# Token shifts without copies: transposes that read the residual sum at two token offsets, and a shifted input written by the last addition of a layer

### What does this kernel compute?

```python
def shift_token(t):
    t1, t2 = jnp.split(t, 2, axis=-1)
    t2 = jnp.pad(t2, ((0, 0), (1, 0), (0, 0)))[:, :-1]
    return jnp.concatenate([t1, t2], axis=-1)

def _layer(x, wqkv, qs, ksc, wo, lg, lb, w1, b1, w2, b2):
    h = shift_token(x)
    qkv = h @ wqkv
    q, k, v = jnp.split(qkv, 3, axis=-1)
    ...
    q = l2norm(q) * qs
    k = l2norm(k) * ksc
    q, k = rotary_xpos(q, k)
    o = local_attention(q, k, v)
    o = o.transpose(0, 2, 1, 3).reshape(b, n, INNER)
    x = x + o @ wo
    h = shift_token(x)
    mu = h.mean(-1, keepdims=True)
    var = h.var(-1, keepdims=True)
    h = (h - mu) / jnp.sqrt(var + 1e-05) * lg + lb
    h = h @ w1 + b1
    a, g = jnp.split(h, 2, axis=-1)
    h = a * jax.nn.gelu(g, approximate=False)
    x = x + h @ w2 + b2
    return x
```

### What does the change do?

The buffer `fT` and its two copies go. `x1` gets a zero column ahead of each sequence, and step N reads it directly: for each tile of 128 tokens two products with `x1` as the stationary operand and 64 columns of the identity as the moving one, the first at the token's own offset for channels 0 to 63, the second one token earlier for channels 64 to 127 (four 128x64 products in place of two 128x128 transposes).

The two `hT` copies go for all but the first two blocks. In step y VectorE does the addition three times: half of the channels into `hT`, the other half into `hT` one token later, and then the whole into `xi_all`. The wait for the projections that read `hT` moves with them. ScalarE gets a step w, one small Gelu on a constant, ahead of the first gelu (in `lb` behind the store of the normed input, in `ld` ahead of it). The step orders of all engines in `lb` are new, and in `ld` those of ScalarE and VectorE lose and gain the steps named. In the new order of `lb`, D0.1, P0.0 and D0.2 stand at the end of a round and not at the head of the next.

```diff
@@ -47,19 +47,19 @@
 ORDER = {
     "lb": {
         "pe": """
-            D0.1'' P0.0' D0.2'' P0.1' V0.0' Q0.0 R1.0' Q0.1 R1.1' V0.1' R1.2' R1.3' Q0.2 O0.0' S1.0' Q0.3
-            S1.1' O0.1' Q0.4 W0.0' P1.0' P1.1' V1.0' Q0.5 V1.1' O1.0' Q1.0 O1.1' R0.0 W1.0' Q1.1 N0.0' R0.1 Q1.2
-            R0.2 R0.3 Q1.3 B0.0' S0.0 F0.0' S0.1 F0.1' F0.2' D0.0' Q1.4 Q1.5""",
+            P0.1' V0.0' R1.0' Q0.0 Q0.1 R1.1' V0.1' R1.2' R1.3' Q0.2 S1.0' O0.0' O0.1' S1.1' Q0.3 W0.0' P1.0'
+            Q0.4 V1.0' P1.1' Q0.5 V1.1' Q1.0 O1.0' O1.1' R0.0 W1.0' Q1.1 N0.0' R0.1 Q1.2 R0.2 R0.3 Q1.3 B0.0'
+            S0.0 F0.0' F0.1' S0.1 F0.2' Q1.4 D0.0' D0.1' Q1.5 P0.0 D0.2'""",
         "act": """
-            g0.1'' g0.2'' e0.0' e0.1' v1.0' p0.0' h0.0 p0.1' v1.1' q0.0 r1.0' q0.1 r1.1' r1.2' r1.3' q0.2
-            o0.0' o0.1' q0.3 e1.0' e1.1' p1.0' p1.1' v0.0 v0.1 o1.0' q1.0 o1.1' x0.0' q1.1 r0.0 r0.1 q1.2 r0.2
-            r0.3 q1.3 n0.0' g0.0'""",
+            e0.1' p0.0' v1.0' p0.1' v1.1' r1.0' q0.0 r1.1' q0.1 r1.2' r1.3' q0.2 o0.0' o0.1' q0.3 e1.0' p1.0'
+            e1.1' p1.1' v0.0 q1.0 o1.0' o1.1' v0.1 q1.1 r0.0 r0.1 q1.2 r0.2 r0.3 q1.3 n0.0' w0.0 g0.0' g0.1'
+            g0.2' e0.0""",
         "dve": """
-            y0.0'' h0.0 n0.0' n0.1' r0.0 n0.2' n0.3' r0.1 r0.2 m1.0' m1.1' r0.3 n1.0' n1.1' n1.2' n1.3' r1.0
-            x0.0' l0.0' r1.1 k0.0' r1.2 r1.3 e0.0' m0.0 m0.1 e0.1' e0.2'""",
+            n0.0' n0.1' r0.0 n0.2' n0.3' r0.1 r0.2 m1.0' m1.1' r0.3 n1.0' n1.1' n1.2' n1.3' r1.0 x0.0' l0.0'
+            r1.1 k0.0' r1.2 r1.3 e0.0' e0.1' m0.0 e0.2' m0.1 y0.0'""",
         "pool": """
-            m0.1' a0.3' t0.0' m0.2' m0.3' s0.0'' a1.0' a1.1' a1.2' i1.0' a1.3' m1.0' m1.1' m1.2' m1.3' a0.0
-            a0.1 a0.2 i0.0 m0.0""",
+            i1.0' m1.0' a1.3' m1.1' t0.0' m1.2' m1.3' a0.0 a0.1 a0.2 i0.0 m0.0 m0.1 a0.3 m0.2 m0.3 s0.0' a1.0
+            a1.1 a1.2""",
     },
     "ld": {
         "pe": """
@@ -67,11 +67,11 @@
             O0.0''' V1.1''' Q1.0'' O1.0''' W0.0''' W1.0''' Q1.1'' N0.0''' R0.0'' R0.1'' Q1.2'' S0.0'' B0.0'''
             S0.1'' F0.0''' F0.1''' F0.2''' D0.0''' D0.1''' D0.2''' R1.0''""",
         "act": """
-            h0.0'' r1.0''' q0.0'' p0.0''' r1.1''' e0.1''' p0.1''' e1.0''' q0.1'' e1.1''' p1.0''' p1.1''' o0.0'''
-            q1.0'' o1.0''' v0.0'' x0.0''' q1.1'' r0.0'' r0.1'' n0.0''' g0.0''' v1.0'' g0.1''' g0.2''' e0.0''""",
+            r1.0''' q0.0'' p0.0''' r1.1''' e0.1''' p0.1''' e1.0''' q0.1'' e1.1''' p1.0''' p1.1''' o0.0''' q1.0''
+            o1.0''' v0.0'' q1.1'' r0.0'' r0.1'' w0.0''' n0.0''' g0.0''' v1.0'' g0.1''' g0.2''' e0.0''""",
         "dve": """
             m0.1''' r0.0'' n0.0''' m1.0''' m1.1''' n0.1''' r0.1'' n1.0''' n1.1''' r1.0'' x0.0''' l0.0''' k0.0'''
-            r1.1'' e0.0''' m0.0'' e0.1''' e0.2''' y0.0''' h0.0'""",
+            r1.1'' e0.0''' m0.0'' e0.1''' e0.2''' y0.0'''""",
         "pool": """
             a1.0''' i1.0''' m1.0''' a1.1''' m1.1''' a0.0'' t0.0 i0.0'' a0.1'' m0.0'' m0.1'' s0.0'''""",
     },
@@ -109,8 +109,6 @@
         self.w_rows = sem(f"{tag}_w_rows")
         self.tables = sem(f"{tag}_tables")
         self.h_top = sem(f"{tag}_h_top")
-        self.h_top2 = sem(f"{tag}_h_top2")
-        self.h_bot2 = sem(f"{tag}_h_bot2")
         self.h_bot = sem(f"{tag}_h_bot")
         self.xi_ready = sem(f"{tag}_xi_ready")
         self.x1_ready = sem(f"{tag}_x1_ready")
@@ -261,9 +259,8 @@
         x_all = sb("x_all", [P, B * S])
         xi_all = sb("xi_all", [P, B * S])
         xT = sb("xT", [P, B * S])
-        x1 = sb("x1", [P, B * S])
+        x1 = sb("x1", [P, B, 1 + S])
         hT = sb("hT", [P, B, PAD + S])
-        fT = sb("fT", [P, B, 1 + S])
         xnT = sb("xnT", [P, B * S])
         xin = sb("xin", [P, T, P])
         ln_h = sb("ln_h", [P, T, P])
@@ -532,7 +529,7 @@
             link = Chain(pool, s.pool_step)
             link(pool.memset(minus_half[:], -0.5))
             pool.memset(hT[:], 0.0).then_inc(s.zeroed, 1)
-            pool.memset(fT[:], 0.0).then_inc(s.zeroed, 1)
+            pool.memset(x1[:, :, 0:1], 0.0).then_inc(s.zeroed, 1)
             pool.memset(kT[:, :, :, 0:PAD], 0.0).then_inc(s.zeroed, 1)
             link(pool.memset(rcs[:, 3 * BS:7 * BS + P], 0.0))
             for i in range(A_SUB):
@@ -681,11 +678,8 @@
                 QK = c.QK
 
 
-                def shift(n, _):
-                    if n >= B:
-                        act.wait_ge(c.xi_ready, n - B + 1)
-                        act.wait_ge(c.proj_full, (n - B + 1) * TS * c.J)
-                    copy(hT[64:P, n % B, PAD + 1:PAD + S], seq(xi_all, n)[64:P, 0:S - 1]).then_inc(c.h_bot, 1)
+                def first_shift(n):
+                    copy(hT[64:P, n, PAD + 1:PAD + S], seq(xi_all, n)[64:P, 0:S - 1]).then_inc(c.h_bot, 1)
 
 
                 def squares(u, t, j):
@@ -752,16 +746,16 @@
                          turn[i % 2][:].rearrange("p (r t) -> p r t", t=P)).then_inc(c.oT_stored, 1)
 
 
-                def shift_ff(m, _):
-                    act.wait_ge(c.x1_ready, m + 1)
-                    copy(fT[64:P, m % B, 2:1 + S], seq(x1, m)[64:P, 0:S - 1]).then_inc(c.h_bot2, 1)
-
-
                 def normed_store(m, _):
                     act.wait_ge(*arrived(c.w_ff, m // B, 64))
                     act.wait_ge(c.ln_back, m + 1)
                     v = vec[:, (m // B) % 2]
                     act.activation(xnT[:, 0:S], acc[:, 0:S], ACT.Identity, bias=v[:, 1:2], scale=v[:, 0:1]).then_inc(c.xn_stored, 1)
+
+
+                def gelu_table(m, _):
+
+                    act.activation(act_first[:], minus_half[:], ACT.Gelu)
 
 
                 def gelu(m, i):
@@ -773,9 +767,11 @@
 
                 TILE_STEPS = {"q": squares, "v": v_store, "r": qk_store, "e": exp, "p": pT_store_32 if c.W == QB else pT_store,
                               "o": oT_store}
-                BLOCK_STEPS = {"h": shift, "x": shift_ff, "n": normed_store, "g": gelu}
+                BLOCK_STEPS = {"w": gelu_table, "n": normed_store, "g": gelu}
 
                 act.wait_ge(s.x_ready, before)
+                for n in range(B):
+                    first_shift(n)
                 for n in range(c.N + c.LAG):
                     for kind, b, u, i in steps(c.order["act"], n, c.N):
                         if kind in TILE_STEPS:
@@ -931,18 +927,13 @@
 
             def layers(c, consts):
                 QK = 2 * c.NQ
+                for n in range(B):
+                    dve.tensor_scalar(hT[0:64, n, PAD:PAD + S], seq(xi_all, n)[0:64, :], 1.0, None, ALU.mult).then_inc(c.h_top, 1)
                 dve.wait_ge(consts, 32)
                 slots = 2 * QB if c.W == QB else P
                 for i in range(2):
                     link(dve.tensor_copy(mask[:, i, :].rearrange("p (h k) -> p h k", k=slots),
                                          maskf[:, i:i + 1, 0:slots].to_broadcast([P, CHUNK // slots, slots])))
-
-
-                def shift(n, _):
-                    if n >= B:
-                        dve.wait_ge(c.xi_ready, n - B + 1)
-                        dve.wait_ge(c.proj_full, (n - B + 1) * TS * c.J)
-                    dve.tensor_scalar(hT[0:64, n % B, PAD:PAD + S], seq(xi_all, n)[0:64, :], 1.0, None, ALU.mult).then_inc(c.h_top, 1)
 
 
                 def rotate(u, t, j):
@@ -1009,9 +1000,7 @@
 
                 def residual(m, _):
                     dve.wait_ge(c.wo_full, TS * (m + 1))
-                    dve.tensor_tensor(seq(x1, m), acc[:, 0:S], seq(xi_all, m), ALU.add).then_inc(c.x1_ready, 1)
-                    dve.wait_ge(c.x1_ready, m + 1)
-                    dve.tensor_scalar(fT[0:64, m % B, 1:1 + S], seq(x1, m)[0:64, :], 1.0, None, ALU.mult).then_inc(c.h_top2, 1)
+                    dve.tensor_tensor(x1[:, m % B, 1:1 + S], acc[:, 0:S], seq(xi_all, m), ALU.add).then_inc(c.x1_ready, 1)
 
 
                 def ln_stats(m, _):
@@ -1041,11 +1030,20 @@
 
                 def xi_store(m, _):
                     dve.wait_ge(c.w2_full, m + 1)
-                    dve.scalar_tensor_tensor(seq(xi_all, m), acc[:, 0:S], vec[:, (m // B) % 2, 2:3], seq(x1, m),
+                    dve.wait_ge(c.x1_ready, m + 1)
+                    b2 = vec[:, (m // B) % 2, 2:3]
+
+                    if m + B < c.N:
+                        dve.wait_ge(c.proj_full, (m + 1) * TS * c.J)
+                        dve.scalar_tensor_tensor(hT[0:64, m % B, PAD:PAD + S], acc[0:64, 0:S], b2[0:64], x1[0:64, m % B, 1:1 + S],
+                                                 ALU.add, ALU.add).then_inc(c.h_top, 1)
+                        dve.scalar_tensor_tensor(hT[64:P, m % B, PAD + 1:PAD + S], acc[64:P, 0:S - 1], b2[64:P],
+                                                 x1[64:P, m % B, 1:S], ALU.add, ALU.add).then_inc(c.h_bot, 1)
+                    dve.scalar_tensor_tensor(seq(xi_all, m), acc[:, 0:S], b2, x1[:, m % B, 1:1 + S],
                                              ALU.add, ALU.add).then_inc(c.xi_ready, 1)
 
```

(13 more changed lines are left out.)

### What did one profiled run look like?

The page is one execution under the profiler, slowest core; times in us unless marked ns, Lnnn a source line. Parts: engine busy times, 40 slices in busy tenths (PEclk is TensorE's granted clock), DMA queues, the critical chain, the costliest instruction groups (busy, mean ns, idle before and its releaser), DMA issues.

```text
span 739.6 us, 25065 instructions; the slowest of 8 cores (731.9 to 739.6 us)
## 1 busy us (share of the span) xinstructions
PE 666.5 (90%) x10342; PEld 473.4 (64%) x10342; DVE 506.3 (68%) x1067; ACT 405.5 (55%) x727; POOL 416.4 (56%) x767
## 2 busy tenths in 40 slices
PE   6998889999899989999999999998787978988986
PEld 4776546666666666666666666665767856655665
DVE  4675577878787878787878777775246555676752
ACT  2673265757575757565656666665246114566462
POOL 3001587767777777767767776775026037546530
PEclk9899999999999999999999999999899797999999
DMA  6300711121314131413232222111030030000000
GB/s 153 95 3 2 186 43 42 43 78 47 108 43 121 51 105 46 116 51 105 56 108 73 83 56 71 46 39 46 2 114 1 1 94 2 1 1 1 3 1 15
DMA packets 35217, 41.58 MB, mean 56 GB/s; under 512 B 6520, under 2 KB 19872, under 8 KB 35104
## 3 DMA queue, kind: packets, MB, share of 16 engines
q1 hardware_dynamic: 34672, 39.91, 19.6%
q10 hardware_dynamic: 432, 0.07, 0.1%
HBM read 22.13 MB, written 0.26 MB: 30 GB/s over the span
## 4 chain that ended last, share of the span: by engine, by line
PE 54%; DVE 19%; POOL 13%; issue 7%; ACT 5%; DMA 0%; DVEq 0%; POOLq 0%; ACTq 0%
PE proj L1155 14%; PE sc L1155 12%; PE acc L1155 6%; PE turn L1155 5%; PE turn L1306 4%; PE ops L1155 4%; DVE ssq L956 3%; POOL rcs L597 3%; POOL rcs L584 2%; DVE rcs L963 2%; DVE rcs L962 2%; PE turn L1228 2%; PE turn L1407 2%; DVE a_nmax L900 2%; PE turn L1356 2%
## 5 line engine op out<-in xcount | busy, mean ns | idle before, releaser
L1155 PE MATMUL proj<-wqkv,hT 128*128 128x512 f32 x336 | 178.3, 620 | 15.5 <-DVE rcs L963 8.5
L584 POOL TENSOR_TENSOR rcs<-rcs 128x512 f32<-128x512 f32 x112 | 141.8, 1271 | 64.2 <-DVE rcs L963 62.8
L597 POOL TENSOR_TENSOR rcs<-rcs,inv 128x512 f32<-128x512 f32 x112 | 115.3, 1053 | 1.6
L956 DVE TENSOR_REDUCE ssq<-region 128x8 f32<-128x512 f32 x112 | 75.7, 676 | 46.6 <-PE turn L1306 24.4
L696 ACT ACTIVATE region<-proj 128x512 f32<-128x512 f32 x112 | 66.9, 597 | 55.8 <-PE proj L1155 55.2
L962 DVE TENSOR_TENSOR rcs<-proj,rots 128x512 f32<-128x512 f32 x112 | 76.2, 680 | 0.0
L963 DVE TENSOR_TENSOR rcs<-proj,rots 128x512 f32<-128x512 f32 x112 | 76.1, 680 | 0.0
L1155 PEld LDWEIGHTS proj<-wqkv,hT 128*128 128x128 f32 x336 | 52.9, 191 | 34.1 <-issue 14.8
L638 ACT ACTIVATE oT<-turn 128x512 f32<-128x512 f32 x68 | 40.5, 596 | 57.3 <-PE turn L1407 54.6
L1306 PEld LDWEIGHTS turn<-ident,rcs 128*128 128x128 f32 x448 | 51.9, 142 | 27.6 <-issue 14.2
L1306 PE MATMUL turn<-ident,rcs 128*128 128x128 f32 x448 | 64.7, 277 | 4.6 <-POOL rcs L597 3.9
(11 more groups left out here) (207 smaller groups left out, 1388.5 us busy)
## 6 DMA issues: line engine op xcount, KB each, us to landing
v_win<-v_tile SPq DMA_DIRECT2D x96, 130.0 KB, 2.4
wqkv<-in_L0f_wqkv SPq DMA_DIRECT2D x36, 256.0 KB, 3.4
v_win<-v_tile SPq DMA_DIRECT2D x72, 65.0 KB, 2.1
wo<-in_L0f_wo SPq DMA_DIRECT2D x24, 128.0 KB, 3.9
w<-in_L0f_w SPq DMA_DIRECT2D x6, 341.0 KB
wqkv<-in_L1f_wqkv SPq DMA_DIRECT2D x6, 256.0 KB, 5.6
rows<-in_lb_rows SPq DMA_DIRECT2D x6, 128.0 KB, 4.3
w<-in_L0f_w SPq DMA_DIRECT2D x6, 128.0 KB
```

The lines of the kernel that those rows point to most:

```text
L584: pool.tensor_tensor(rc[k % 4], rc[k % 4], rs[k % 4], ALU.add).then_inc(c.summed, 1)
L597: pool.tensor_tensor(v, v, f, ALU.mult).then_inc(c.roped, 1)
L956: dve.tensor_reduce(ssq[:, u % 2, 8 * j:8 * j + 8], sq[k % 2].rearrange("p (h d) -> p h d", d=HD), AX_X, ALU.add).then_inc(c.sum_ready, 1)
L1155: return pe.matmul(o, l, r, start=start, stop=stop, skip_group_check=True)
```

### How long did it take before?

| | |
|---|---|
| median of 3 runs | 741.05 us (738.0 to 772.32) |
| the profiled execution's own time | 741.34 us |
| its span on the slowest core | 739.6 us (8 cores: 731.9 to 739.6) |
| TensorE (PE) busy | 666.5 us, 90% of the span |
| VectorE (DVE) busy | 506.3 us, 68% |
| ScalarE (ACT) busy | 405.5 us, 55% |
| GpSimd (POOL) busy | 416.4 us, 56% |
| chain that ended last, by engine | PE 54%, DVE 19%, POOL 13%, issue 7%, ACT 5% |

### Faster or slower?

Run time went down by 1.3%.

The changed kernel takes 729.79 us (median of 5 runs, 728.67 to 730.79) against 740.15 us; the ratio to the kernel before is 0.9869, 95% interval 0.985 to 0.9888. That is 1.3% faster, on the forecast side and inside the range of 727 to 745 us, but twice the 5 us that were forecast. Medians here are of all runs; ratios and their intervals leave out the slow runs, those in which one die ran at a lower clock, as the 772.32 us one of the kernel before.

The account below looks back on a forecast made before the run. TensorE was taken to pace the steady layers. The terms, 4 + 1 - 2 + 2.5 + 1 + 4 = 10.5 us, less about half for overlap, gave 5 us of gain: 736 us, range 727 to 745.

Parts of the forecast that it names:

- overlapping waits take back about half of the sum: Over the whole sum of 10.5 us: another wait takes back about half, leaving 5 us of gain.
- TensorE paces the steady blocks: Steady layers: TensorE sets the pace, busy 95.35 of 100 us at granted clock 1.00, VectorE 77.64, ScalarE 63.80.
- the products cost 0.1 us a block more than the transposes: Step N: four products, 0.13 us each, 0.53 against 0.42 us a block, an estimated 2 us more in all.
- taking the copies away saves at most 0.27 us a block ahead of the transposes and 0.1 ahead of the projections: TensorE's waits for fT and hT: at most 4.3 and 1.8 us over 16 blocks, entered as 4 and 1.
- the order recovers idle time, 4 us: First stage: reordering recovers a fifth of TensorE's some 20 us of idle time, 4 us; the weakest term.
- the copy on the open chains: Ends of both stages and four last blocks: fT copy of 0.42 us on the chain, some six places, 2.5 us.
- the early table load: Gelu table load of 1.24 us, at the end: loading earlier gives 0.2 us a block, 1 us in all.
- three additions in a row on VectorE: Next step's rotations and maxima start later; TensorE waits half a microsecond more in each of 12 blocks: 747 us.

### Why the prediction had the right side and half the size

The forecast was 5 us of gain, on the premise that TensorE paces the steady layers and that copies on other engines are worth only TensorE's waits. The kernel gained 10.4 us (740.15 to 729.79 us).

**The main cause, outright.** Over half of the gain, 5.0 us of the 8.9 by which the mean core got shorter, lies in ten steady blocks of the first six layers, 364.3 to 359.2 us. In the one profiled execution of each kernel it came in full only with both parts of the change, the new step order and the shift without copies. The new order alone made them 2.4 us shorter, the shift without copies alone 0.1 us, the two together 5.0. With only the transposes' copies put back into the changed kernel 2.0 us of it went, with only the copies of the projection's input 0.7. TensorE sets the pace there, and the copies had kept its weight loads waiting; taking them away was worth more than the dearer products that replace the transposes, but only in the new order. The second piece of the gain is the last block before the state-space layer, 36.3 to 34.1 us in the mean, 2.2 us; this counts more in the kernel's time, as the slowest core sets it: that core took 37.9 us there before, and the slowest core of the changed kernel 34.5.

**That overlapping waits take back about half of the sum: wrong, and the time was missed here.** The terms added up to 10.5 us before half was taken off; 10.4 came. No overlap of that size showed: the new order alone gave 6.5 us of kernel time, the shift without copies alone 4.9, both together 10.4 of the 11.4. That the undiscounted sum comes so near is luck, as its terms were wrong in both directions, by the paragraphs below, and it held nothing for the last block.

**That TensorE paces the steady blocks: borne out.** With the four products that turn the residual sum made twice, 1.0 us of work more a block, ten blocks took 9.3 us more and the idle time of TensorE stayed at 1.1 us a block. The later layer-norm statistics of that kernel were not separated from the added work. On its clock the trace is plain there: 1.00 of full, which is the 2.4 GHz level.

**That the products cost 0.1 us a block more than the transposes: wrong.** The prediction multiplied four products by 0.13 us. That is the share of one matmul instruction, and a float32 product here is two: 64 products in the kernel stand as 128 instructions of 0.127 us, a transpose as one. The four cost 1.0 us a block, the two transposes 0.42. The busy time of a block rose by 0.4 us through the shifts, in either order, where 0.1 had been forecast: 4 us in ten blocks. The Trainium skill, "FP8 and Floating Point Precision", section "TensorE Precision Notes", says that true FP32 takes four passes through the array; the trace agrees in so far as a product stands as two instructions where a transpose is one; the passes themselves no run here shows. The row could have told it: the output product has 16 products a block and stood as 288 instructions for nine blocks, 32 a block.

**That taking the copies away saves at most 0.27 us a block ahead of the transposes and 0.1 ahead of the projections: too small, and this error hid the other.** The wait was read from the matmuls' row. The idle time really falls by 0.4 us a block in the old order and by 0.7 in the new one (1.7 to 1.1), because the wait for the copy stands on the weight loads: 1.1 us at each of these steps in the kernel before (9.7 us for nine), where the matmuls' row shows 0.27; with the new order and the copies it was 1.3 us (12.0 for nine), in the changed kernel 0.57. In the old order gain and cost cancel, 364.3 and 364.2 us. In the new order the gain is larger than the cost; why the copies are waited for longer there was not isolated. For the input of the projections the forecast of 1 us is about what putting those copies back showed (0.7 us in the steady blocks, 0.2 in the last layers).

**That the order recovers idle time, 4 us: another mechanism, and 2.4 us in the steady blocks.** By itself it made ten blocks 2.4 us shorter (the kernel 6.5 us, with the last block and what varies between executions), and TensorE's idle time did not fall (1.6 to 1.7 us a block). Its busy time fell, 34.8 to 34.5 us, for the same products. The rows of the transposes of the attention's output and of their weight loads, kernel before and new order alone, core 4, 140 to 480 us, show one part of it:

```profile
L1407 PE MATMUL turn<-ident,o_tok 128*128 128x128 f32 x152 | 24.4, 283 | 0.0
L1407 PEld LDWEIGHTS turn<-ident,o_tok 128*128 128x128 f32 x152 | 16.7, 140 | 13.0 <-DVE o_tok L1005 8.8 <-issue 2.5
```

```profile
L1407 PE MATMUL turn<-ident,o_tok 128*128 128x128 f32 x152 | 20.3, 277 | 0.0
L1407 PEld LDWEIGHTS turn<-ident,o_tok 128*128 128x128 f32 x152 | 16.9, 141 | 5.8 <-issue 4.8
```

Both stand for 152 transposes, the first with 4.1 us more, and in the new order their weight loads no longer wait for VectorE's result (8.8 us before). Without the copies the same row went from 24.3 to 20.3 us with the order. Other rows gained or lost 2 us (the feed-forward products 20.1 to 17.7, the transposes of the probabilities 21.9 to 23.9). Which neighbours in the order bring that was not isolated.

**That the copy on the open chains gives 2.5 us and the early table load 1 us: wrong.** At the end of each stage the chain from the residual addition to the last addition grew, from 10.75 to 11.02 and 10.95 us. There the copy of 0.42 us went, but eight instructions that take 1.7 us from the addition's start to the statistics stand where 1.46 us stood before. With the copies and transposes back the chain of the last layers took 10.68 us, so the early Gelu is worth 0.07 us there. The table load of 1.24 us had run beside the first products, as was thought, but the 0.2 us left over for it was no saving either. What `ld` did gain is in its steady periods, 0.3 us a block (84.3 to 83.3 us for three), four fifths of it by the transposes' copies.

**What the prediction did not have at all: the last block.** In the kernel before, TensorE stopped for 1.9 to 2.7 us on five of eight cores in the scores of the last tile and waited for nothing that the trace shows; on core 0 the granted clock behind it was 0.51 in the mean from 513 to 520 us, and 0.50, the 1.2 GHz level, from 515 to 519. Those cores took 37.1 to 38.6 us, the three others 33.2 to 34.1. The changed kernel's stops in that block are 1.2 us at most, its clock stays at 1.00 on every core, and the block takes 33.7 to 34.5 us. The Trainium skill, "TensorE: Matmul & The Clock Gate", Part 1, says that the throttled state is the default and that activity releases it; the trace agrees in the rise, ahead of which TensorE of core 0 was busy for 4.00 of 4 us (515 to 519) at a granted clock of 0.50. The fall does not hang on the stop alone: with the transposes' copies put back the clock fell behind stops of 1.66 us on two cores and not behind stops of 1.93 us on two others, and in the old order without copies it fell on two cores (to 0.50 from 520 to 525 us on core 3) with no gap over 0.83 us in that block. The stop is not tied to the new order: it was absent with the new order alone, and came back on five cores (1.4 to 1.9 us) with only the transposes' copies put back, which took 35.9 to 37.4 us there against 34.0 on the other three. Six filler products ahead of it in the kernel before shortened it to 1.2 us at most and the kernel by 0.24% (ratio 0.9976). That these 2 us of the mean, and more of the slowest core, belong to the change's idea is therefore not shown; they may belong to where its instructions happen to lie, for which the last section has evidence.

**The danger named, three additions in a row on VectorE:** it did not come. They take 0.475, 0.489 and 0.484 us, the first two are all that the next projection needs, and VectorE of core 4 was busy for 78.4 of 100 us against 77.8 before. With the two copies of the projection's input back in place of two of the additions, the steady blocks took 0.7 us more.

### What carries over to other kernels?

Price an instruction by what one source-level operation issues: count the instructions of a row against the blocks it covers before multiplying its mean. When the pacing engine trades idle time for work, read the wait from its weight loads too, and ask what the order puts in front of it: here a trade worth nothing in one order gave 2.7 us of ten steady blocks in another. Do not take half off a sum for overlap without a row that shows the overlap. Look at every core in the stretches where a pipeline drains, because the slowest one sets the time, and a short stop there can be paid twice: with the transposes' copies put back the block took some 2 us more on cores that only stopped (35.9 to 36.3 against 34.0) and some 3 us more where the clock fell too (36.9 and 37.4).

### What did the runs show of the hardware that was not expected?

A stop of TensorE of up to 2.73 us in the midst of independent products, on some cores of an execution and not on others, with no semaphore behind it. The DMA queues' lines of core 0 of the kernel before, from 510 to 511 us, within its stop (packets, MB, share of the 16 engines):

```profile
q1 hardware_dynamic: 45, 0.06, 25.7%
q8 instruction: 1, 0.02, 6.0%
```

TensorE went on at 512.41 us. Core 4 had a packet of the instruction queue between 505 and 507 us and another between 507 and 509, ahead of the same products; core 0 had none from 505 to 510 us, while the transfers of the values' window (q1) took 52 to 59% of the DMA engines. That suggests instructions fetched too late, behind those transfers, and two more things on record speak for it. The wait stands at a fixed place in the program: on all eight cores it is ahead of the same matmul instruction, behind the fifth of the last tile's second half, from 0.14 us on core 4 to 2.73 on core 0. With six products (twelve instructions) put in ahead of the scores it came twelve instructions earlier in them. And that instruction started 2.3 to 2.8 us after a packet of the instruction queue did on every core (core 0: packet at 510.10, start at 512.41), and 2.2 to 3.0 us after one in the eleven stops of 0.68 to 1.93 us in these scores of the two other kernels that stopped there. So how long a core stands depends on how early it gets to that place. No run moved the packets or the transfers, so that the fetch is the cause, and that the transfers delay it, is not shown.

At the granted clock of 0.50 sixteen instructions of the output product took 3.79 us on core 0; at 1.00 they took 2.05 us on core 4.
